# Shared feed-forward stage: earlier slot finding, and a store waited for one stage later

### What does this kernel compute?

```python
def _L0_ffn_ref(x, gate_w, w_gate, w_up, w_down, sh_gate, sh_up, sh_down, se_gate_w):
    ...
    scores = xf @ gate_w.T
    ew, ei = jax.lax.top_k(scores, TOP_K)          # TOP_K = 2 of 8
    ew = jax.nn.softmax(ew, axis=-1)
    ...
    shared = jax.nn.silu(xf @ sh_gate.T) * (xf @ sh_up.T) @ sh_down.T
    sgate = jax.nn.sigmoid(xf @ se_gate_w.T)
    return (routed + sgate * shared).reshape(Bb, Tt, Cc)

x = x + _L0_ffn_ref(_layernorm(x, axis=-1), ...)
```

### Which lines change?

PE's counting matmuls become a function `counts(g)`. It is called behind the third quarter of the group's units (f = 2), in the last group behind the second (f = 1), where it stood behind the fourth. DVE's `place_slots` is called ahead of the next quarter's `hidden`, where it stood behind the taking of the next group's rows. SP no longer waits for the stores of x2 at the end of the stage; the semaphore is handed to the experts' stage, where POOL waits for it ahead of the first addition into x2.

```diff
+        def placed_in(last):
+            return 1 if last else 2
...
             load_expert(GROUPS - 1)
             store_x(GROUPS - 1)
-            sp.wait_ge(x_stored, 16 * GROUPS)
+
             sp.wait_ge(xn_stored, 16 * GROUPS)
             sp.wait_ge(rows_zeroed, 32)
...
+            def counts(g):
+                pe.wait_ge(chosen_ready, g + 1)
+                pe.wait_ge(slots_ready, g)
+                for j in range(GROUP):
+                    pe.matmul(cnt[:, j, :], ones[:, P:2 * P], chosen[:, j, :], start=(j == 0), stop=True,
+                              skip_group_check=True)
+                    ins = pe.matmul(cnt[:, j + 1:, :], ones[:, 0:P],
+                                    chosen[:, j:j + 1, :].broadcast_to([P, GROUP - j, E1]),
+                                    start=(j == 0), stop=(j == GROUP - 1), skip_group_check=True)
+                ins.then_inc(cnt_full, 1)
...
                     if f == 0:
                         route_back(g)
-
-                pe.wait_ge(chosen_ready, g + 1)
-                pe.wait_ge(slots_ready, g)
-                for j in range(GROUP):
...
-                ins.then_inc(cnt_full, 1)
+                    if f == placed_in(last):
+                        counts(g)
                 if not last:
                     transposes(g + 1, False)
...
                 for f in range(2, HSC1):
+                    if f == placed_in(last) + 1:
+                        place_slots(g, steps)
                     hidden(g, f)
                     hidden_low(g, f)
                 if not last:
                     for c in range(CC):
                         take_x(c, (g + 1) * CC + c + 1)
-                place_slots(g, steps)
...
                 pool.wait_ge(y_ready, number(t, r) + 1)
                 if least(t, r, 1):
                     pool.wait_ge(added, number(t, r) * 16)
+                else:
+                    pool.wait_ge(x_stored, 16 * GROUPS)
                 carry(n)
```

More of the change, by code:

```diff
@@ L1132, in _ @@
             group(GROUPS - 1, True)
-        return used
+        return used, x_stored
 UNROLL1 = 8
@@ L1140, with first_ffn_experts @@
 QKV_PIECES = [(c, j) for j in range(3) for c in range(CC)]
-def first_ffn_experts(nc, ident, w13, w13_loaded, w2, w_down, xs, table, x2, tile_expert, tile_slot, w_qkv, w_p,
+def first_ffn_experts(nc, x_stored, ident, w13, w13_loaded, w2, w_down, xs, table, x2, tile_expert, tile_slot, w_qkv, w_p,
                       qkv_loaded, wq_h, wq_l, qkv_high, qkv_split):
@@ L2786, in program @@
                 w13_loaded = weights.enter_context(nc.semaphore("w13_loaded"))
-                finished = first_ffn_shared(nc, finished, scattered, x1, x2, ident, ones, w13_loaded, route1, sh_gate, sh_up, sh_down, w_gate1,
+                finished, x_stored = first_ffn_shared(nc, finished, scattered, x1, x2, ident, ones, w13_loaded, route1, sh_gate, sh_up, sh_down, w_gate1,
                                  w_up1, w13, rows_1, table_1, tile_expert, tile_slot)
@@ L2793, in program @@
                 w_p = weights.enter_context(nc.sbuf_tensor("w_p", [P, CC, 3 * C], F32, side="right"))
-                first_ffn_experts(nc, ident, w13, w13_loaded, w2, w_down1, rows_1, table_1, x2, tile_expert,
+                first_ffn_experts(nc, x_stored, ident, w13, w13_loaded, w2, w_down1, rows_1, table_1, x2, tile_expert,
                                   tile_slot, w_qkv, w_p, qkv_loaded, wq_h, wq_l, qkv_high, qkv_split)
```

### What does the profiler show before the change?

One profiled execution on the slowest core, in us unless ns is written; L12 is line 12 of the kernel. 1 busy time (PEld: TensorE's weight loads), 2 busy tenths in 40 slices (PEclk: granted clock), 3 DMA queues, 4 the chain that ended last, 5 costly groups with the idle time before them and its releaser, 6 DMA issues. The chain is left out here.

```text
span 2735.9 us, 37062 instructions
## 1 busy us (share of the span) xinstructions
PE 2378.3 (87%) x11745; PEld 1591.5 (58%) x11746; DVE 1368.9 (50%) x2585; ACT 805.9 (29%) x1530; POOL 1015.9 (37%) x1311
## 2 busy tenths in 40 slices
PE   6999999997799995999999689898648876888886
PEld 4566666664577774444444556666436553666664
DVE  5666666655543432222223397887946662222222
ACT  4545454552332321111112223232133330111110
POOL 1211212111112122455555354654317775444443
PEclk9999999998899998999999899999868886999998
DMA  3000000000555444555555201100034432899995
GB/s 108 1 32 31 31 31 15 15 16 32 151 109 79 115 63 126 115 89 89 91 90 83 65 31 47 38 31 31 16 132 116 131 116 84 221 252 247 252 258 113
DMA packets 137781, 252.77 MB, mean 92 GB/s; under 512 B 34464, under 2 KB 44064, under 8 KB 137696
## 3 DMA queue, kind: packets, MB, share of 16 engines
q1 hardware_dynamic: 79712, 120.94, 16.3%
q0 software_dynamic: 35584, 64.69, 12.9%
q10 hardware_dynamic: 22400, 66.07, 8.0%
HBM read 167.66 MB, written 83.98 MB: 92 GB/s over the span
## 5 line engine op out<-in xcount | busy, mean ns | idle before, releaser
L1314 PE MATMUL c_up<-w,c_xgT 128*128 x576 | 273.7, 598 | 1.6 <-ACT c_xgT L1341 1.6
L414 ACT ACTIVATE a_w<-a_sc,a_shift 128x256 f32<-128x256 f32 (+3 forms) x512 | 229.1, 534 | 147.3 <-PE a_sc L327 143.7
L257 POOL TENSOR_TENSOR a_carrier<-a_shift 128x1 f32<-128x1 f32 x128 | 42.1, 329 | 520.9 <-ACT a_w L414 520.9
L2129 POOL DMA_INDIRECT table<-e_token_now,e_slot_now x192 | 190.3, 991 | 58.7 <-issue 58.7
L1665 PE MATMUL d_qkv_p<-wq_h,d_xnT_h 128*128 128x512 f32 x368 | 162.2, 441 | 15.8 <-POOL d_xnT_l L1607 15.8
L1314 PEld LDWEIGHTS c_up<-w,c_xgT 128*128 128x128 f32 x576 | 104.6, 192 | 107.4 <-issue 107.4
L1687 PE MATMUL d_op<-d_wo,d_aoT 128*128 128x512 f32 x256 | 123.4, 627 | 30.8 <-ACT d_aoT L1755 30.8
L1666 PE MATMUL d_qkv_p<-wq_l,d_xnT_h 128*128 128x512 f32 x368 | 148.4, 403 | 0.0
L1667 PE MATMUL d_qkv_p<-wq_h,d_xnT_l 128*128 128x512 f32 x368 | 148.4, 403 | 0.0
L1299 PE MATMUL c_yp<-w,c_hT 128*128 x288 | 137.1, 599 | 5.3 <-DMA w<-in_w_down_dram 4.2
L1237 POOL TENSOR_TENSOR c_carrier<-ident 128x1 f32<-128x1 f32 x144 | 69.3, 481 | 191.8 <-DMA x<-c_y,c_ids 94.8
(11 more groups left out here) (340 smaller groups left out, 5896.3 us busy)
## 6 DMA issues: line engine op xcount, KB each, us to landing
wg_ring<-in_w_gate_dram ACTq DMA_DIRECT2D x56, 384.0 KB, 4.0
wu_ring<-in_w_up_dram ACTq DMA_DIRECT2D x56, 384.0 KB, 5.3
wd_ring<-in_w_down_dram ACTq DMA_DIRECT2D x56, 384.0 KB, 6.7
x<-a_xt SPq DMA_DIRECT2D x8, 1024.0 KB, 4.3
b_xt<-x SPq DMA_DIRECT2D x8, 1024.0 KB, 5.6
rows<-b_xn SPq DMA_DIRECT2D x8, 1024.0 KB, 5.5
x<-b_xt SPq DMA_DIRECT2D x8, 1024.0 KB, 12.4
d_xt<-x SPq DMA_DIRECT2D x32, 256.0 KB, 2.8
```

The lines of the kernel that those rows point to most:

```text
L414: nc.scalar.activation(w[:, s % W_RING, r, P * kc:SEQ], sc[:, r, P * kc:SEQ], ACT.Relu, bias=shift[:], scale=ATTN_SCALE).then_inc(sc_taken, 1)
L1314: ins = pe.matmul(up[:, p, :], xgT[:, p, P * c:P * (c + 1)], w13[:, bass.ds(e * CC + c, 1), :].rearrange("p a f -> p (a f)"), start=(c == ...
L2129: nc.gpsimd.indirect_dma_start(table, bass.IndirectOffsetOnAxis(ap=slot_now[:, at, i, k:k + 1], axis=0), token_now[:, at, i:i + 1], None, ...
```

### How long did it take before?

| | us |
|---|---|
| Time, median of 3 runs | 2752.59 |
| Lowest and highest of the 3 | 2743.83 to 2754.16 |
| Time of the profiled execution | 2737.68 |
| Span of the profiled execution | 2735.9 |
| Group 6 of the shared stage: 969.7 to 1014.1, of which PE is busy | 44.4, 41.68 |
| Last group: 1014.1 to 1055.6, of which PE is busy | 41.5, 39.48 |
| From there to the first matmuls of the experts: 1055.6 to 1078.0, of which PE is busy | 22.4, 1.54 |

### Did it help?

Change in run time: +0.5%.

| | before | after |
|---|---|---|
| Median, us (20 runs each) | 2742.96 | 2757.57 |
| Lowest and highest | 2733.95 to 2754.16 | 2748.82 to 2769.64 |
| Span of the profiled execution | 2735.9 | 2754.2 |

The ratio is 1.005 with a 95% interval of 1.0039 to 1.0062: the changed kernel is slower by 0.5%, 10.7 to 17 us.

A forecast was written before the change was run, and what follows sets the result against it. The prediction took PE to bound the kernel inside a group, and one wait at the stage's end. Its terms, 12.2 - 11.8 = +0.4 us, left the time where it was: 2753 us, range 2741 to 2761.

The forecast's parts named there:

- a gain of 11.8 us at the end of the shared stage: Stage's end: without SP's wait for the last x2 store, about 11.8 of the 14.3 us before the first lists go.
- a loss of 12.2 us inside its groups: Inside the groups: counts ahead of quarter 3 delay its end and ACT's chain, so down projections start later, 12.2 us altogether.
- the 2.6 us allowed for leaving the stage: Stage's end: 2.6 us allowed for leaving the block after DVE's last sum, which sets the end without the wait.
- the lists would queue behind the moving store: Stage's end: only half of the 11.8 us gained, time about 2759 us; no separate chance given.
- keeping POOL from becoming the new end: Stage's end: the last group's earlier scatters stop POOL from setting the new end; no separate size given.
- 1.5 us later in each of seven groups and 1.7 us in the last: 12.2 us: Down projection's start in each group: delayed through ACT's chain by counts moved ahead of quarter 3; 12.2 us in sum.
- DVE's slot finding costs nothing at either place: Inside the groups: slot finding is free at the old or new place, since DVE's sums wait for PE anyway.

### Why the forecast's range held only by luck: the end was sized right, the groups at less than half their loss

The changed kernel is 0.5% slower (2757.57 against 2742.96 us; ratio 1.005, 1.0039 to 1.0062). The main cause is the new place of PE's eight counting matmuls in groups 0 to 6. With these matmuls and the slot finding they feed put back there, and everything else as changed, the kernel took 2733.39 us (ratio to the kernel before 0.9971, 0.9959 to 0.9983).

The forecast was no change, from a gain of 11.8 us at the end of the shared stage and a loss of 12.2 us inside its groups: 2753 us, in a range of 2741 to 2761. That the measured 2757.57 us lies in this range is luck. The range stood on a time before of 2752.59 us, the median of three runs; over 20 runs the kernel before took 2742.96 us. Laid around that time, the same range would end near 2751 us. The forecast sum was 0.4 us more than before; 14.61 us more were measured.

The gain was right in sum. The lists of the experts' stage follow the last store of x2 by 2.46 us where they followed by 14.34 us, a gain of 11.88 us; the 2.6 us allowed for leaving the stage, for which the forecast names no row, thus measured 2.46 us. That the lists would queue behind the moving store was the feared way to a slower kernel; it did not come: POOL's first work on a list starts 2.13 us after the first list's issue, against 1.81 us before. The forecast put the gain down to the dropped wait, though, and gave the earlier scatters only the part of keeping POOL from becoming the new end. With SP's wait for the stores put back, the lists still came 5.58 us behind the store: 8.76 us came with the last group's earlier scatters, 3.12 us more with the dropped wait. With the scatters out of its way the 1 MB store landed in 4.2 us in place of 11.1 us.

The loss had one mechanism right and lacked a second of about the same size. The right one is the term "1.5 us later in each of seven groups and 1.7 us in the last: 12.2 us". The chain behind the last quarter of hidden units, through ACT and DVE, did move by about that: with ten unread matmuls per group put into the hole that the counts left, which keep PE busy there, the kernel took 2740.51 us, the six loop groups were 46.02 to 46.04 us long, 1.57 to 1.60 us more than before, the last 1.72 us more, and the stage lost 12.81 us. The step that failed is the sum, which has this delay as its only loss and puts at nothing, without a reason, what the hole does to PE's clock. In the changed kernel the stage lost 27.71 us, and the other 14.90 us came with the clock. The counts had kept PE busy while it would have waited for that chain; without them it stood idle, in the sixth loop group, for 2.51 us and then 0.55 us, where it had stood idle for 0.96 us and 0.80 us. Its clock was at 0.50 by the end of the first of these stretches and stayed there for about 6.5 us (1022.0 to 1028.5), so that the first matmuls of the down projection took 0.63 us each in place of 0.40. One group of the six escaped this: it kept a clock of 1.00 and lost 1.58 us, the chain alone, while the others lost 3.10 to 4.26 us.

That DVE's slot finding costs nothing at either place held as far as the runs go, with the counts early: with it alone put back, five of the six loop groups stayed within 0.12 us of the changed kernel's, the sixth among them with 48.22 against 48.24 us, and the second took 0.80 us longer at a lower mean clock.

### What carries over to other kernels?

Work that seems to stand in PE's way may be what fills its wait for another engine's chain: before moving it ahead, see in the timeline whether that chain starts later by it, and how long PE will then stand idle. Count an idle stretch of PE with what follows it, since the clock may be at half for several microseconds after, and compare the granted clock of the stretches before and after a change. At the end of a stage, see what else is moving beside the transfer that is waited for: here issuing the scatters earlier took 8.76 us off the end of the stage, and dropping the wait 3.12 us more.

### What did the runs show of the hardware that was not expected?

- An idle stretch of 2.51 us, with transposes on either side, came with the lower clock in five of the six loop groups of the changed kernel; the same 2.51 us in group 3 (idle from 876.5 to 879.0, with the second pair of transposes at 1.25 us) did not. In the two other runs that leave this hole it is group 3 again that keeps a clock of 1.00 and takes 46.02 us. Ten unread matmuls per group, 2.54 us of PE work, kept the clock at 1.00 in all of them.
- In the changed kernel the clock did not fall at the same place of each group: in group 6 between 1021.5 and 1022.0, in the idle stretch itself; in group 2 only after 833.5, when both pairs of transposes were done at full clock and the down projection had begun (0.69 from 833.5 to 835.0, 0.50 from 835.0 to 836.0). The Trainium skill ("TensorE: Matmul & The Clock Gate", Part 1) says of the clock's rise that its moment depends on where in a free-running observation the first matmul falls. The same of its fall would fit these places and the group that escaped, but no run here shows it.
- A 1 MB store landed in 11.1 us when it was issued behind scatters still under way, and in 4.2 us without them, although a scatter moves little data: in the microsecond in which the kernel before issued that store (1055 to 1056), the trace has 32 packets of scatters and 0.00 MB. The stores of the other groups show the same, with 8.3 to 14.1 us close behind scatters and 4.2 to 6.3 us well behind them. By what way the scatters hold up the store is not shown.
